# Placing the background matmuls of an attention kernel behind the values, in four column tiles

**Profile.** How to read it: one execution, slowest core, us unless ns; L and a number is a source line. 1 busy time by engine, 2 the same in 40 slices (tenths; PEclk the granted TensorE clock), 3 DMA queues, 4 the chain that set the end, 5 groups by cost and what they waited for, 6 DMA issues and landing times.

```text
span 2130.3 us, 64672 instructions; the slowest of 8 cores (2112.2 to 2130.3 us)
## 1 busy us (share of the span) xinstructions
PE 1880.1 (88%) x22280; PEld 707.9 (33%) x22544; DVE 1528.7 (72%) x2684; ACT 1926.4 (90%) x2049; POOL 288.8 (14%) x301
## 2 busy tenths in 40 slices
PE   5986888989999899989999899998999899999976
PEld 2432333333333333333333333333333333333323
DVE  2764866777688777877687767877777776877655
ACT  2697999999999999999999899999999999999973
POOL 1000000121011110120011101111111200211121
PEclk9999999999999999999999999999999999999998
DMA  9863210131122312222121211312131311323121
GB/s 164 166 140 96 84 45 29 45 95 48 37 84 68 88 47 57 68 74 78 40 84 58 93 48 35 94 56 85 41 94 50 101 32 42 104 86 118 44 71 40
DMA packets 78742, 155.94 MB, mean 73 GB/s; under 512 B 16224, under 2 KB 46944, under 8 KB 78432
## 3 DMA queue, kind: packets, MB, share of 16 engines
q1 hardware_dynamic: 65248, 108.96, 16.4%
q0 software_dynamic: 13184, 42.83, 8.7%
HBM read 107.65 MB, written 40.76 MB: 70 GB/s over the span
## 4 chain that ended last, share of the span: by engine, by line
ACT 45%; PE 25%; issue 15%; DVE 6%; DMA 5%; SPq 2%; ACTq 1%; DVEq 0%; POOL 0%; another core or an unknown queue 0%; POOLq 0%
ACT Psb L1088 45%; PE PS L907 8%; PE PS L958 6%; PE PS L968 2%; PE PS L851 2%; PE PS L933 2%; SPq L536 1%; DMA wbuf<-hG 1%; PE PS L880 1%; DMA bf_sb<-sinT 1%; ACTq L1082 1%; DMA rbc<-rec 1%; DVE dz_sb L1245 1%; DVE rec L1231 1%; PE PS L1000 1%
## 5 line engine op out<-in xcount | busy, mean ns | idle before, releaser
L1088 ACT ACTIVATE Psb<-PS 128x1024 bf16<-128x1024 f32 x1920 | 1843.7, 1025 | 97.2 <-PE PS L907 74.7
L907 PE MATMUL PS<-Qsb,Ksb 64*128 64x512 bf16 x3840 | 752.6, 386 | 114.4 <-ACT Psb L1088 103.6
L958 PE MATMUL PS<-Psb,Vsb 128*32 128x512 bf16 x7680 | 591.8, 385 | 0.3
L907 PEld LDWEIGHTS PS<-Qsb,Ksb 64*128 64x128 bf16 x3840 | 198.6, 93 | 626.3 <-issue 619.9
L968 PE MATMUL PS<-Psb,ones_sb 128*32 128x256 bf16 x7680 | 377.8, 273 | 0.0
L968 PEld LDWEIGHTS PS<-Psb,ones_sb 128*32 128x32 bf16 x7680 | 207.1, 97 | 205.8 <-issue 2.6
L1245 DVE TENSOR_SCALAR dz_sb<-PS 128x512 int32<-128x512 f32 x256 | 173.1, 676 | 73.1 <-PE PS L922 64.5
L1271 DVE SCALAR_TENSOR_TENSOR dP_sb<-dm_sb,dz_sb 128x512 bf16<-128x512 f32 x256 | 176.7, 690 | 51.8 <-DVE dz_sb L1262 27.2
L958 PEld LDWEIGHTS PS<-Psb,Vsb 128*32 128x32 bf16 x7680 | 132.1, 94 | 207.0 <-issue 192.9
L1257 DVE SCALAR_TENSOR_TENSOR dm_sb<-dm_sb 128x512 f32<-128x512 f32 x256 | 200.6, 784 | 0.1
L1262 DVE SCALAR_TENSOR_TENSOR dz_sb<-de_sb,dz_sb 128x512 f32<-128x512 f32 x256 | 192.4, 752 | 0.0
(11 more groups left out here) (124 smaller groups left out, 1164.6 us busy)
## 6 DMA issues: line engine op xcount, KB each, us to landing
rbc<-rec SPq DMA_DIRECT2D x512, 32.0 KB, 1.9
X<-h SPq DMA_DIRECT2D x28, 512.0 KB, 4.2
x_scr<-X SPq DMA_DIRECT2D x28, 512.0 KB, 2.8
X<-x_scr SPq DMA_DIRECT2D x28, 512.0 KB, 3.6
wbuf<-wf_p POOLq DMA_DIRECT2D x28, 512.0 KB, 6.5
out<-X SPq DMA_DIRECT2D x28, 512.0 KB, 2.7
wbuf<-wo_p POOLq DMA_DIRECT2D x28, 512.0 KB, 6.7
X<-W_ffn SPq DMA_DIRECT2D x16, 512.0 KB, 4.3
```

The source lines that it names most:

```text
L907: m = pe.matmul(PS[:, b0 + 512 * hh:b0 + 512 * (hh + 1)], Ksb[rows, k0:k0 + 128], Qsb[rows, 512 * p:512 * (p + 1)], tile_position=(64 * hh ...
L958: pe.matmul(PS[32 * j:32 * (j + 1), b0:b0 + 512], Vsb[:, v0:v0 + 32], Psb[:, p0 + 512 * (j // 2):p0 + 512 * (j // 2 + 1)], start=first and ...
L1088: act.activation(Psb[:, 1024 * (g % 4):1024 * (g % 4 + 1)], PS[:, 1024 * (g % 2):1024 * (g % 2 + 1)], AF.Exp, scale=ESCALE).then_inc(sem[" ...
```

**Old kernel.**

- time, median of 3 runs: 2141.69 us (2137.77 to 2286.39)
- profiled execution: 2131.82 us, span 2130.3 us (cores 2112.2 to 2130.3)
- granted TensorE clock, mean of a core: 0.988 to 0.991
- busy: PE, PEld: 1880.1 us (88%), 707.9 us (33%)
- busy: ACT, DVE, POOL: 1926.4 us (90%), 1528.7 us (72%), 288.8 us (14%)
- exponentials that ran in 320 to 380 us (first tile, few background steps): 64 in 60 us, clock 1.00
- exponentials in 560 to 620 us, and in 680 to 740 us (with background steps): 61, and 57, in 60 us, clock 1.00
- last tile: wait ahead of the output matmuls for the last normalised pair: 7.50 us; the first output matmul after it starts at 2073.85 us
- last tile: first transpose, behind all 64 output matmuls: 2087.95 us

**Computes.**

```python
c_kv = h @ W_dkv + b_dkv
c_q = h @ W_dq + b_dq
...
scores = jnp.einsum('bqhd,bkhd->bhqk', q, k) / jnp.sqrt(jnp.float32(DH))
attn = jax.nn.softmax(scores, axis=-1)
out = jnp.einsum('bhqk,bkhd->bqhd', attn, v)
return out.reshape(bsz, seq, H * DH) @ W_o + b_o
...
x = _layernorm(x + attn_ref(x))
w = simulate_quantize_int4(kernel)
y = jnp.einsum('bsd,df->bsf', x, w) + bias
lora = jnp.einsum('bsr,rf->bsf', jnp.einsum('bsd,dr->bsr', x, a), b)
x = _layernorm(x + y + lora)
```

**Change tried.** Background steps move from even g to odd g, where they come right behind `values`. Their 128-column matmuls are issued as four matmuls of 32 columns each, in the four column tiles; transposes likewise; the LoRA matmul takes 32 columns instead of 16 (the pad is zero at the end and the next chunk's weights otherwise; rows 16 to 31 of the result aren't read). For the last tile, six of the eight output sums get 7 of their 8 chunks ahead of the wait for the last pair.

```diff
-    a_sb = sbt("a_sb", [128, 128], BF16)
+    a_sb = sbt("a_sb", [128, 128 + RANK], BF16)
...
-            u = 2 * int(t * TU / 512 + 0.5)
+            u = 2 * int(t * TU / 512 + 0.5) + 1
...
+            def cols_mm(out, w, x, start, stop):
+
+                for j in range(4):
+                    m = pe.matmul(out[32 * j:32 * (j + 1), :], w[:, 32 * j:32 * (j + 1)], x,
+                                  start=start, stop=stop)
+                return m
+
+            def q_mm(qt, out, w):
+                if qt:
+                    return cols_mm(out, w, cq_sb[:, :], True, True)
+                return pe.matmul(out, w, cq_sb[:, :])
...
-                        m = pe.matmul(bank(7), osb_tok(qt, sub, c),
-                                      wbuf[:, 1024 * c + 512 * half:1024 * c + 512 * (half + 1)],
-                                      start=(c == 0), stop=(c == 7))
+                        m = cols_mm(bank(7), osb_tok(qt, sub, c),
+                                    wbuf[:, 1024 * c + 512 * half:1024 * c + 512 * (half + 1)],
+                                    c == 0, c == 7)
...
-                        t = pe.transpose(PSb[:, 7168 + 128 * c:7168 + 128 * (c + 1)],
-                                         x1b[:, 128 * c:128 * (c + 1)], ident_sb[:, :])
+                        for j in range(4):
+                            t = pe.transpose(
+                                PSb[32 * j:32 * (j + 1), 7168 + 128 * c:7168 + 128 * (c + 1)],
+                                x1b[:, 128 * c + 32 * j:128 * c + 32 * (j + 1)], ident_sb[:, :])
...
-                        m = pe.matmul(PS[0:16, 3584:3712], a_sb[:, 16 * c:16 * (c + 1)],
+                        m = pe.matmul(PS[0:32, 3584:3712], a_sb[:, 16 * c:16 * c + 32],
                                       osb_tok(qt, sub, c), start=(c == 0), stop=(c == 7))
...
-                        pe.matmul(bank(7), osb_tok(qt, sub, c),
-                                  wbuf[:, 1024 * c + 512 * half:1024 * c + 512 * (half + 1)],
-                                  start=(c == 0), stop=False)
+                        cols_mm(bank(7), osb_tok(qt, sub, c),
+                                wbuf[:, 1024 * c + 512 * half:1024 * c + 512 * (half + 1)],
+                                c == 0, False)
...
+            early = [(0, 0), (0, 1), (1, 0), (1, 1), (2, 0), (3, 1)]
+            pe.wait_ge(sem["nrm_done"], NPAIR - 1)
+            for c in range(4):
+                pe.wait_ge(ld_wo[c], 16 * (LAST + 1))
+            for i, half in early:
+                for c in range(7):
+                    out_mm(i, half, c)
+            pe.wait_ge(sem["nrm_done"], NPAIR)
             for i in range(4):
                 for half in range(2):
-                    for c in range(8):
...
+                    for c in range(7 if (i, half) in early else 0, 8):
+                        m = out_mm(i, half, c)
                     m.then_inc(sem["mm_oe"], 1)
```

More of the change, by code:

```diff
@@ L123 @@
     "d_s", "d_z", "d_me", "d_x", "d_u", "d_p", "d_v",
-    "init", "bias_in", "x1b_done", "bias_e",
+    "init", "a_pad", "bias_in", "x1b_done", "bias_e",
     "mm_ckv", "mm_cq", "mm_kr", "mm_kn", "mm_v", "s_done", "pv_done", "mm_misc",
@@ L663, in _ @@
             gp.memset(ones_sb[:, :], 1.0).then_inc(sem["init"], 1)
+            gp.memset(a_sb[:, 128:128 + RANK], 0.0).then_inc(sem["a_pad"], 1)
             for s in range(2, NSP):
                 load_h(s)
-            gp.dma_start(out=a_sb[:, :], in_=dr["a_l"]).then_inc(sem["ld_tail"], 16)
+            gp.dma_start(out=a_sb[:, 0:128], in_=dr["a_l"]).then_inc(sem["ld_tail"], 16)
             gp.dma_start(out=bpad_sb[:, :], in_=dr["bpad"]).then_inc(sem["ld_tail"], 16)
@@ L758, in q_step @@
                         pe.wait_ge(sem["ev_misc"], n)
-                    pe.matmul(out, wqr_sb[:, 128 * blk:128 * (blk + 1)], cq_sb[:, :]
-                              ).then_inc(sem["mm_misc"], 1)
+                    q_mm(qt, out, wqr_sb[:, 128 * blk:128 * (blk + 1)]
+                         ).then_inc(sem["mm_misc"], 1)
                 if st[0] == "qp":
@@ L763, in q_step @@
                     pe.wait_ge(sem["ev_misc"], n)
-                    pe.matmul(out, wq_sb[:, 128 * p:128 * (p + 1)], cq_sb[:, :]
-                              ).then_inc(sem["mm_misc"], 1)
+                    q_mm(qt, out, wq_sb[:, 128 * p:128 * (p + 1)]
+                         ).then_inc(sem["mm_misc"], 1)
             def ckv_mm(s):
@@ L868, in tail_step @@
                         pe.wait_ge(sem["ld_tail"], 64)
+                        pe.wait_ge(sem["a_pad"], 1)
                     for c in range(8):
-                        m = pe.matmul(PS[0:16, 3584:3712], a_sb[:, 16 * c:16 * (c + 1)],
+                        m = pe.matmul(PS[0:32, 3584:3712], a_sb[:, 16 * c:16 * c + 32],
                                       osb_tok(qt, sub, c), start=(c == 0), stop=(c == 7))
@@ L879, in tail_step @@
                     for c in range(2 * c2, min(8, 2 * c2 + 2)):
-                        pe.matmul(bank(7), osb_tok(qt, sub, c),
-                                  wbuf[:, 1024 * c + 512 * half:1024 * c + 512 * (half + 1)],
-                                  start=(c == 0), stop=False)
+                        cols_mm(bank(7), osb_tok(qt, sub, c),
+                                wbuf[:, 1024 * c + 512 * half:1024 * c + 512 * (half + 1)],
+                                c == 0, False)
                     if c2 == 4:
-                        pe.matmul(bank(7), zb_sb[:, :], bpad_sb[:, 512 * half:512 * (half + 1)],
-                                  start=False, stop=True).then_inc(sem["mm_misc"], 1)
+                        cols_mm(bank(7), zb_sb[:, :], bpad_sb[:, 512 * half:512 * (half + 1)],
+                                False, True).then_inc(sem["mm_misc"], 1)
             def scores(g):
@@ L988, in _, with out_mm @@
             values(NG - 2)
+            def out_mm(i, half, c):
+                return pe.matmul(bank(2 * i + half), osb_tok(LAST, i, c),
+                                 wbuf[:, 1024 * c + 512 * half:1024 * c + 512 * (half + 1)],
+                                 start=(c == 0), stop=(c == 7))
             pe.wait_ge(sem["exp_done"], NG)
             pe.wait_ge(sem["ev_misc"], n_misc)
+            early = [(0, 0), (0, 1), (1, 0), (1, 1), (2, 0), (3, 1)]
[6 more added lines that the diff above has]
+            pe.wait_ge(sem["nrm_done"], NPAIR)
             for i in range(4):
                 for half in range(2):
-                    for c in range(8):
[L996 to L1002, removed]
+                    for c in range(7 if (i, half) in early else 0, 8):
+                        m = out_mm(i, half, c)
                     m.then_inc(sem["mm_oe"], 1)
```

**Effect.** New time over old: 1.0404, so slower.

The changed kernel takes 2225.95 us (four runs, 2224.08 to 2227.26) against 2140.22 us (four runs of the kernel before): 4.0% slower, ratio 1.0404 (95% interval 1.0383 to 1.0424). The point forecast was 2190 us, the range 2105 to 2230 us; slower by over 2% had the largest of its chances, 0.47. Some runs of these kernels had one die at a lower granted clock and took longer, so ratios and comparisons leave them out (2286.39 us, one of the four before; 2272.05 and 2349.62 us, two of the four with VectorE's background alone one step later).

What follows compares the result with a forecast made beforehand. ScalarE's exponentials bound the loop (1843.7 us, 97.2 us idle). Stalls of +85 and +18 us, less 46 us of vanishing background stalls and 8 us in the last tile, net about +49 us: 2190 us, range 2105 to 2230 us.

Steps and rivals of the forecast that it cites:

- a pair's stall: Background pair between odd and even scores: inserts 0.44 us, so about 0.37 us of ScalarE idle time.
- Half of the stalls: In the loop, a stall gives slack to the next period, so it was counted for every second step.
- TensorE's saving: Steps behind the values drop two layout changes: 0.2 us times some 630 steps, about 130 us of TensorE.
- The strongest rival: Dense stretches lack TensorE time; 130 us saved returns most background idle time, near 2090 us; faster by over 2%: 0.2.
- stalls of +85 and +18 us: Between odd and even scores: 448 full pairs at half of 0.37 to 0.4 us; 180 smaller steps at about 0.1 us.
- the subtraction: Of ScalarE's old 97.2 us idle, less first tile (16) and d_values (35), 46 us of background stalls vanish.
- The last tile: Early sums use the 7.5 us wait and bring transposes forward; VectorE's adds and statistics keep part: -8 us.

**Why the prediction was right, and where it was too low.**

The direction and the range came out, by the mechanism that was named: stalls of ScalarE behind late even scores. The size was short by 36 us of the 86 us measured.

**The main cause.** Moving the background matmuls from behind the even scores to behind the values put 0.44 us more between the start of the odd scores and the start of the even ones, where the values and the softmax sums (0.76 us) already stood. The loop's rate is set by ScalarE, at 0.92 us an exponential. Even scores that come late leave it idle: on core 4, 86.9 us ahead of the exponentials became 199.5 us. With only the place undone (column tiles and early sums kept) the kernel took 2143.47 us against 2142.69 us, ratio 1.0002; the changed kernel took 2225.95 us. The place is the whole of the loss.

**The path that counts.** Scores have two buffers, so odd scores start when the exponential two steps back ends, and the even scores must be there two exponentials after that, 1.84 us (twice 0.92 us). The changed kernel's rows, from its timeline, add up as follows:

```profile
564.74 0.39 PE L923 MATMUL PS<-Qsb,Ksb 64*128 64x512 bf16 x2
565.54 0.39 PE L923 MATMUL PS<-Qsb,Ksb 64*128 64x512 bf16 x2 [0.41 <-ACT Psb L1111]
565.87 0.62 PE L974 MATMUL PS<-Psb,Vsb 128*32 128x512 bf16 x8
566.31 0.39 PE L984 MATMUL PS<-Psb,ones_sb 128*32 128x256 bf16 x8
566.52 0.61 PE L750 MATMUL PS<-wbuf,osb 128*32 128x512 bf16 x8
567.06 0.71 PE L923 MATMUL PS<-Qsb,Ksb 64*128 64x512 bf16 x4
```

Odd scores start at 565.54, the even ones behind the values and the background at 567.06: 1.52 us. The next exponential starts at 567.61, 0.55 us later, and the odd scores had started 0.15 us after the end of the exponential that released them (565.40 us in the trace). Together 2.22 us, against 1.84 us allowed: the measured idle time of 0.38 us. In the kernel before, with only the values between them, the even scores started 1.08 us after the odd ones, at 465.92 us and then

```profile
467.00 0.39 PE L907 MATMUL PS<-Qsb,Ksb 64*128 64x512 bf16 x2
```

With the same hand-over times the sum is 1.78 us, just short enough. The prediction took its price from one `d_values`, the step with the values of a VectorE-made chunk: 0.34 us of it had made ScalarE idle for 0.27 us in the kernel before. From that it sized a pair's stall at 0.37 us, which is right.

**Half of the stalls, as an average.** The forecast held that a stall gives slack to the next period, and counted every step at half. The trace says where this holds. Take, on core 4, the full pairs with no `d_values` beside them and no wait of TensorE for another engine just before. 251 of them stand two g behind the step before: 137 have any idle time of ScalarE behind them (over 0.05 us), and the mean of all is 0.14 us. 122 stand four g behind it: 120 have idle time, and the mean is 0.38 us. A stall there has no late neighbour that gives it slack, and counts in full. Together they make 0.22 us a pair, near the forecast's 0.19 us, because of how the steps happen to be spaced; as a rule, "every second step" was partly luck. Two runs agree with half on average. With one of two chunks of each pair left out (0.22 us less, 448 times) the kernel took 2179.93 us, 46 us less, where half says 49 us and the full length 99 us. With full-width matmuls at the same place (0.11 us more, up to 630 times) it took 2254.14 us, 28 us more; half says at most 35 us. In that run's trace (core 7) the two means are 0.19 and 0.48 us: 0.05 us more for pairs two g behind, 0.10 us more for those four g behind.

**TensorE's saving was real, and didn't pay for the place.** A step behind the values enters no new layout: the softmax sums ahead of it take 0.22 us, and 0.33 us ahead of a full-width pair. The Trainium skill says in "TensorEngine Tiling (Array Packing)", Key Properties, that changing the tiling mode drains TensorE; the traces agree, with about 0.1 us a change here. The column form was worth 28 us at the new place and nothing at the old one, where a pair takes 0.54 us in either form. The strongest rival, that TensorE's total is what the dense stretches lack and the time ends near 2090 us, is refuted: 99 us of TensorE work less, at this place, still left the kernel 1.7% slower than before the change (2179.93 against 2142.69 us).

**The terms that were mis-sized.** The forecast of 2190 us was 36 us too low. For the loop it had +57 us: stalls of +85 and +18 us, less 46 us for stalls of background work that would vanish. The loop grew by 95.8 us on core 4 and 80.4 us on core 0. The step that failed was the subtraction. Its 46 us were what the sum left over of the old 97.2 us, and were not read from a row. The idle times of ScalarE over 0.05 us, core 4 in both kernels, can be sorted by what TensorE did from the end of the exponential three steps back until the late scores:

| ScalarE idle, us | before | after |
|---|---|---|
| TensorE had itself waited, nearly always for VectorE | 35.3 | 66.6 |
| no such wait, but background work | 20.7 | 125.8 |
| neither, but `d_values` | 23.6 | 4.5 |
| none of these | 1.7 | 1.0 |

So at most 20.7 us were stalls from the length of background work that could vanish with the move, and the new ones came to 125.8 us, not 103 us. The largest share of the old idle time stood behind waits of TensorE for VectorE (for the emptying of the shared PSUM bank and for the queries, above all). The forecast had no term for these, and counted most of them as returned: they didn't vanish but grew. TensorE's waits for VectorE in the loop took 35.5 us before and 48.1 us after. Not all of the 112.6 us of added idle time lengthens the loop, since fewer exponentials now have a small delay that hides in the overlap with the one before: 693 started 0.96 to 1.1 us after the one before, and 186 do after the change. The table is a reading of two traces; no run isolates its first row. A lower granted clock doesn't explain the loss: inside the loop it was 0.50 (1.2 of 2.4 GHz) for 13.7 us before and 34.1 us after on core 4, but for 27.3 and then 20.5 us on core 0, whose loop grew by 80.4 us all the same.

The last tile was mis-sized too, by less: early sums were to bring 8 us. From the last exponential's start to the end it took 68.5 us before and 65.3 us after on core 0, and 69.7 and 67.4 us on core 4, so 2 to 3 us came back. In the rows of after,

```profile
2160.83 14.46 PE L1008 MATMUL PS<-wbuf,osb 128*128 128x512 bf16 x60 [3.84 <-DMA wbuf<-wo_p]
2167.48 0.69 DVE L1260 TENSOR_TENSOR osb<-pvc,rbc 128x512 bf16<-128x512 f32 x1 [7.52 <-DMA rbc<-rec]
...
2171.37 0.69 DVE L1396 TENSOR_TENSOR Ksb<-PS,Ksb 128x512 f32<-128x512 f32 x1 [3.19 <-PE PS L1008]
```

the early sums wait 3.84 us for the output weights, run on past the last normalised pair (ready at 2168.17), and VectorE's first add comes 3.2 us behind it, where it came 0.9 us behind it before (2073.70 to 2074.61 us). The first transpose comes earlier, 9.0 us behind the last normalised pair instead of 14.3 us, which more than pays for that, but little of the 8 us is left.

**VectorE's order.** Two runs split the move. With TensorE's steps alone one step later (behind even scores) the kernel took 2187.52 us, so 45 us of loss were left, more than was expected. With VectorE's steps alone one step later it took 2229.11 and 2233.94 us: the loss stayed whole. So VectorE's order isn't a second cause in the changed kernel. In the first of the two, VectorE waited 139.5 us for TensorE's results ahead of its adds (97.4 us in the changed kernel, 89.6 us with both at the old place). Sorted as in the table above, ScalarE's idle time behind waits of TensorE is 90.0 us in that run and 54.1 us with both at the old place, and this is nearly all of the rise in idle time from 109.8 to 146.1 us. So the two engines hold each other up there. Why TensorE waits longer was not isolated.

**What to carry to other kernels.**

Where a bottleneck engine is fed through two buffers, don't ask how busy the feeder is; add up the path from one release to the next hand-over, both semaphore hops included, and put extra work into the half that has slack. Work that fits a layout better is no gain if it must stand in the fuller half: here 0.1 us saved at a change of layout cost a stall of 0.38 us wherever the period before had none, 0.22 us on average over pairs that nothing else delayed. A stall that already happens, such as that of one `d_values` (0.27 us of idle time for 0.34 us of work), measures the price of putting more there. And before old idle time is counted as returned, ask of each stall what the feeder did ahead of it: here 35.3 of 86.9 us stood behind the feeder's own waits, and stayed.

**What the runs showed of the hardware that had not been expected.**

That the split form is free. A full-width pair issued as eight column-tile matmuls of 512 columns is four times as many instructions, with a weight load each, yet takes 0.54 us with the change of layout behind it, exactly as the two full-width matmuls do, and the whole kernel at the old place ran at a ratio of 1.0002 (0.9987 to 1.0017) to the kernel before.
